# Cross-attention with a mixture of experts: x and the queries in four blocks, and the start's transfers in another order

## The chip, the cores and the metric

The kernel runs on one core of a Trainium2 chip. The metric is device time in microseconds for one execution of the whole program. The core has the engines TensorE (PE in the profile), VectorE (DVE), ScalarE (ACT), GpSimd (POOL) and SyncE (SP). Each runs its own list of instructions in order and waits for the others by semaphores. SP issues nearly all transfers; 16 DMA engines carry them out.

## What is computed

Cut to what matters; 32 sequences of 56 tokens attend to 32 contexts of 1500 rows, and a mixture of experts follows.

```python
x = x + xattn(layernorm(x), ctx, ctx, mask, Wq, Wk, Wv, Wo)
x = x + ffn(layernorm(x), gate_w, wg, wu, wd, sg, su, sd)

def xattn(query, key, value, mask, Wq, Wk, Wv, Wo):
    Q = (query @ Wq).reshape(b, 56, 4, 4, 16) / sqrt(16)   # 16 heads in 4 groups
    K = (key @ Wk).reshape(b, 1500, 4, 16)
    V = (value @ Wv).reshape(b, 1500, 4, 16)
    scores = einsum('bqghd,bkgd->bghqk', Q, K) + slope * (k - q)
    w = softmax(where(mask, scores, lowest), axis=-1)
    return einsum('bghqk,bkgd->bqghd', w, V).reshape(b, 56, 256) @ Wo
```

`ffn` chooses 6 of 32 experts for a token and adds a shared expert; the change does not touch it.

## The kernel before

Keys and queries are kept as sums of three bf16 parts. A part is cut from the fp32 value by subtraction, POOL for keys (L849 to L855), DVE for queries (L970 to L974). The parts stand on top of each other in the contracted dimension: `qst` holds six bands of 16 rows (`QBANDS`, parts 0,0,0,1,1,2) for all 16 heads and 1792 tokens, `kst[p]` the matching bands of keys of one batch, and 13 rows below (`EXTRA`, `MASKROW`) carry the position terms, the maximum and the mask. Parts reach their bands by a way through DRAM: written to `k_parts` or `q_parts` ("out"), read again into `kst` or `qst` ("back").

For each batch there is a **max pass** of 24 units `u.0` to `u.23` (PE L498 into one of two PSUM banks, DVE maximum L1026), in three thirds of the keys (`THIRD`), eight units each. Then the maxima are turned into rows of `qb` (PE L528, DVE L999), and the scores with exponentials (`st`, PE L465, ACT L705) and the sums with the values (`pv`, PE L479) follow. All batches go through one list, `ORDER`: while batch b has its scores, batch b+1 has its max pass and batch b+2 its keys and values projected (`kv.t.h`, PE L510, copied by ACT L722 and L723, turned by `vt.t`, L519). Every engine walks the same list through `part(b, ...)`, taking the entries that its flags include. PE runs strictly in that order, so an entry that waits holds all behind it.

SP's `part` does the keys' way for batch b+2, third by third: it waits for POOL's cuts, issues two writes (L361), waits for their landing (`kw_done`), and issues three reads into `kst` (L365) and a mask row (L368). `load_ctx` at its head fetches the context of batch b+3. ACT's copy of key third k waits for `kw_done` of third k-2, since `kparts` has two buffers.

**The start** runs before the loop over batches. SP issues the loads (L328 to L339), `mask_bias` and `alive_row` (L342, L343), waits, and loads `alive` (L346). `first_batch` projects and places the keys of batch 0. All of x is normalised on DVE (`layer_norm`, L946 to L961; its root on ACT, L726), turned on PE (L454), copied by ACT (L732), and projected to queries in eight steps (L565) that ACT scales (L738, L743) and DVE cuts. SP writes each half of the heads to `q_parts` (L386) and reads it back in six transfers of 16 partitions, 3584 B a run (L391). Only then comes `over_batches`, whose first two parts are the keys of batch 1 and the max pass of batch 0 by itself. POOL scales the queries of batches 0 and 1 (`take_q`, L827) when all of `qst` has come.

These lines of the start are the ones replaced:

```python
            for m in range(2):
                sync.wait_ge(q_cut, 3 * NBLK * (m + 1))
                sync.dma_start(q_parts[m], qparts[m]).then_inc(qw_done, 16)
                sync.wait_ge(qw_done, 16 * (m + 1))
                ...
        def over_batches(eng, part):
            part(-1, -1, 1, kv=True, turn=True)
            part(-1, -1, 1, nxt=True)
            part(0, 0, 0, now=True, nxt=True, turn=True, kv=True)
```

Of the kernel before, what the change touches and what calls it, by code (L numbers as in the profile page):

```python
# [19 lines left out]
ALU = mybir.AluOpType  # L20
# [28 lines left out]

THIRD = [(0, 512), (512, 512), (1024, NK - 1024)]  # L50
# [39 lines left out]
def build(nc, x_nat, x_tr, ctx_tr, mask, w_q, w_kv, w_o, gate_w, w_moe, c_ident, c_identb, c_krows,  # L90
          c_qrows, out_tr):
    ctx = ExitStack()
    with ctx:
# [3 lines left out]
        def sem(name):  # L97
# [53 lines left out]
        maskb = probs[1][:, :].bitcast(BF16)[0:B, 0:NK]  # L151
        qf = [sb(f"qf{p}", [128, BLK], F32, att) for p in range(2)]
# [8 lines left out]
        qparts = [qparts0[:, :, :],  # L161
                  attn_flat[:, 0:3 * T // 2].bitcast(BF16).rearrange("p (n t) -> p n t", n=3)]
# [44 lines left out]
        q_parts = nc.dram_tensor("q_parts", (2, 128, 3, T), BF16, kind="Internal").ap()  # L207
# [5 lines left out]
        x_in = sem("x_in")  # L213
# [19 lines left out]
        qw_done = sem("qw_done")  # L233
        qst_in = sem("qst_in")
        kvin_in = [sem("kvin_in0"), sem("kvin_in1")]
        kv_ready = sem("kv_ready")
# [53 lines left out]
        def first_batch(part):  # L290
            part(-2, -1, 0, kv=True)
# [12 lines left out]

        def included(now, nxt, turn, kv, end):

            has = {"st": now, "pv": now, "u": nxt, "qb": nxt, "mx": nxt, "qm": nxt, "kv": kv, "last": end, "o": end}
# [15 lines left out]
        def _(sync):  # L323
# [3 lines left out]

            sync.dma_start(maskin, mask).then_inc(mask_in, 16)  # L328
            sync.dma_start(xnat, x_nat.rearrange("(n p) d -> p n d", p=128)).then_inc(x_in, 16)
# [5 lines left out]
            load_kvin(1)  # L335
            sync.dma_start(qst[EXTRA:ROWS, :, :], c_qrows).then_inc(rows_in, 16)
            for dst, src in [(identb[:, :], c_identb), (wo[:, :, :], w_o),
                             (gate[:, :, :], gate_w.rearrange("(h p) n -> p h n", p=128))]:
                sync.dma_start(dst, src).then_inc(small_in, 16)  # L339

            sync.wait_ge(mask_cut, 3)
            sync.dma_start(mask_bias, maskb).then_inc(mask_out, 16)  # L342
            sync.dma_start(alive_row, some[:, :]).then_inc(mask_out, 16)  # L343
# [3 lines left out]
                .then_inc(alive_in, 16)  # L347
            def part(b, i, p, now=False, nxt=False, turn=False, kv=False, end=False):
                if now and kv:
                    load_ctx(b + 3, (p + 3) % 2)  # L350
                for t in range(3 if kv else 0):
                    k0, ks = THIRD[t]
                    k = 3 * (b + 2) + t
                    if isinstance(b, int) and b == -2 and t == 2:
                        load_ctx(2, 0)
                    sync.wait_ge(k_cut, 3 * k + 3)
                    for a, z in [(0, 1), (1, 3)]:
                        if now and a == 1:

                            sync.wait_ge(st_ready, NC * b + 4 * t + 4)  # L360
                        sync.dma_start(k_parts[p, a:z, :, k0:k0 + ks].rearrange("n r k -> r n k"),  # L361
                                       kparts[(p + t) % 2][:, a:z, 0:ks]).then_inc(kw_done, 16)
                    sync.wait_ge(kw_done, 32 * (k + 1))
                    for band, m in [(0, 3), (3, 2), (5, 1)]:
                        sync.dma_start(kst[p][band * DH:(band + m) * DH, :, k0:k0 + ks],  # L365
                                       k_parts[p, 0:m, :, k0:k0 + ks].rearrange("n (d g) k -> (n d) g k", g=G)) \
                            .then_inc(kst_in[p][t], 16)
                    sync.dma_start(kst[p][MASKROW:ROWS, :, k0:k0 + ks],  # L368
                                   row(mask_bias, b + 2)[:, k0:k0 + ks].unsqueeze(1).to_broadcast([1, G, ks])) \
                        .then_inc(kst_in[p][t], 16)  # L370

# [9 lines left out]
            first_batch(part)  # L381


            for m in range(2):
                sync.wait_ge(q_cut, 3 * NBLK * (m + 1))
                sync.dma_start(q_parts[m], qparts[m]).then_inc(qw_done, 16)  # L386
                sync.wait_ge(qw_done, 16 * (m + 1))
                if m == 1:
                    sync.dma_start(kst[1][EXTRA:MASKROW, :, :], c_krows).then_inc(rows_in, 16)
                for band, n in enumerate(QBANDS):  # L390
                    sync.dma_start(qst[band * DH:band * DH + DH, m * 8:m * 8 + 8, :],  # L391
                                   q_parts[m, :, n].rearrange("(d h) t -> d h t", h=8)).then_inc(qst_in, 16)
# [53 lines left out]
        def _(pe):  # L446
# [38 lines left out]
            def unit(b, i, n, u):  # L485
# [15 lines left out]
            def project(b, i, p, t, h):  # L501

                k0, ks = THIRD[t]
                if h == 0:
# [3 lines left out]
                    if t == 0:  # L508
# [23 lines left out]
            def part(b, i, p, now=False, nxt=False, turn=False, kv=False, end=False):  # L532
                if nxt and not now:
                    pe.wait_ge(rows_in, 48)
                for w in included(now, nxt, turn, kv, end):
# [14 lines left out]
                    elif w[0] == "last":  # L550
                        values(b - 1, (p + 1) % 2, NPV - 1)

            pe.wait_ge(wkv_in, 32)
            first_batch(part)

            for n in range(NT // 2):
                turn(xnat, n, sbk, xt_ready, xn_done, 0)
            pe.wait_ge(xt_done, NT // 2)
            pe.wait_ge(wq_in, 16)
            for m in range(2):  # L560
                for t in range(NBLK):
                    if m:
                        pe.wait_ge(q_out, 2 * (NBLK * (m - 1) + t + 1))
                    for h in range(2):
                        mm = pe.matmul(qbank[t][:, 0:BLK], wq[:, h, m * 128:m * 128 + 128],  # L565
# [627 lines left out]
```

## Time and profile before

| what | us |
|---|---|
| median of 3 runs (1312.46 to 1317.34) | 1316.66 |
| profiled execution | 1316.07 |
| its span, first to last instruction | 1314.0 |
| first unit of the max pass of batch 0 starts | 116.09 |
| first unit in the scores of batch 0 starts | 137.20 |
| first unit in the scores of batch 1 starts | 163.15 |

All times in the trace are counted from the span's start. Busy shares over the whole span say little here, since the start and the loop over batches have different limits: the start is read from its own stretch. The lists of instructions by engine give starts and durations, the chain of waits gives what released what, and the table of transfers gives the time from issue to landing.

### The profile page before, as it was taken

Reading aid. Unit: us, or ns where it says so; the run is one execution under the profiler, and the core shown is the slowest. Engines: PE = TensorE matmul, PEld = TensorE weight load, DVE = VectorE, ACT = ScalarE, POOL = GpSimd, SP = SyncE. Lnnn points to the kernel's source line nnn. Section 1 sums busy time; section 2 is a strip of 40 time slices with the busy share of each in tenths; the row PEclk is TensorE's granted clock in tenths of the full one; section 3 lists DMA queues with packets and bytes.
Section 4 is the critical chain, followed back from the end, with each engine's and each line's share of the span. In section 5 each row is a group of like instructions: output and inputs, shape, how many; then the busy total and the mean of one; then the engine's idle time right before and its main releaser. Section 6 shows DMA issues by size and latency. Waiting matters only on the chain.

```text
span 1314.0 us, 25661 instructions
## 1 busy us (share of the span) xinstructions
PE 1203.6 (92%) x8540; PEld 827.2 (63%) x8540; DVE 879.3 (67%) x1725; ACT 595.3 (45%) x978; POOL 598.8 (46%) x536
## 2 busy tenths in 40 slices
PE   3703999999999999999999999887999999999998
PEld 1301555555555555555555555446899999999997
DVE  5403688888888888888888888829454544644444
ACT  1400466666666666656666665534322222222221
POOL 2211345455454545545454554203355555455553
PEclk8855899999999999999999999997899999999999
DMA  8697254454545545454554555640423232231310
GB/s 213 167 142 111 65 146 146 128 164 130 164 123 135 158 130 161 128 164 124 135 155 131 159 130 164 241 175 1 92 58 70 53 74 49 64 84 43 85 42 28
DMA packets 87981, 155.46 MB, mean 118 GB/s; under 512 B 11293, under 2 KB 70589, under 8 KB 87133
## 3 DMA queue, kind: packets, MB, share of 16 engines
q1 hardware_dynamic: 87938, 154.89, 44.5%
q8 instruction: 27, 0.44, 0.1%
q14 instruction: 16, 0.13, 0.0%
HBM read 131.50 MB, written 23.35 MB: 118 GB/s over the span
## 4 chain that ended last, share of the span: by engine, by line
PE 81%; DVE 8%; DMA 6%; issue 2%; SPq 1%; ACT 1%; POOL 0%; DVEq 0%; POOLq 0%; ACTq 0%
PE stp L672 20%; PE sbk L498 14%; PE obk L479 11%; PE stp L465 10%; PE misc L510 10%; PE sbk L658 5%; PE misc L519 3%; DVE maxp L1026 3%; PE obk L658 2%; PE misc L658 2%; DMA q_parts<-attn 2%; PE stp L580 2%; DMA qst<-q_parts 2%; DMA alive_row<-some 2%; PE sbk L528 1%
## 5 line engine op out<-in xcount | busy, mean ns | idle before, releaser
L1026 DVE TENSOR_REDUCE maxp<-sbk 112x1 f32<-112x512 f32 (+1 forms) x768 | 491.1, 672 | 154.6 <-PE sbk L498 153.5
L705 ACT ACTIVATE probs<-stp 128x896 f32<-128x896 f32 (+1 forms) x384 | 337.7, 916 | 75.2 <-PE stp L465 73.0
L498 PE MATMUL sbk<-kst,qs 109*112 109x512 bf16 (+1 forms) x768 | 284.9, 394 | 55.0 <-POOL qs L827 46.6
L849 POOL TENSOR_TENSOR kres<-kvf,kparts 64x512 f32<-64x512 f32 (+1 forms) x96 | 108.6, 1131 | 402.8 <-ACT kvf L723 402.8
L672 PE MATMUL stp<-x2parts,wgup 128*128 128x448 f32 x1248 | 275.4, 370 | 0.7 <-issue 0.7
L672 PEld LDWEIGHTS stp<-x2parts,wgup 128*128 128x128 f32 x1248 | 236.3, 189 | 23.2 <-issue 1.1
L498 PEld LDWEIGHTS sbk<-kst,qs 109*112 109x112 bf16 x768 | 94.7, 130 | 196.7 <-DVE maxp L1026 117.7
L510 PE MATMUL misc<-kvin,wkv 128*128 128x512 f32 (+1 forms) x384 | 200.3, 606 | 15.7 <-DMA kvin<-ctx_tr 13.4
L465 PE MATMUL stp<-qb,kst 109*128 109x224 bf16 (+1 forms) x1536 | 205.5, 260 | 2.1 <-ACT probs L705 2.1
L465 PEld LDWEIGHTS stp<-qb,kst 109*128 109x128 bf16 (+1 forms) x1536 | 147.4, 100 | 72.1 <-issue 38.7
L479 PE MATMUL obk<-probs,vaug 128*32 128x224 f32 (+1 forms) x3072 | 188.9, 361 | 0.1
L810 ACT ACTIVATE silu<-stp 128x448 f32<-128x448 f32 x104 | 56.8, 546 | 284.0 <-PE stp L672 284.0
L899 POOL TENSOR_TENSOR scaled<-silu,owned 128x448 f32<-128x448 f32 x96 | 110.8, 1155 | 151.0 <-ACT silu L810 151.0
L1105 DVE TENSOR_TENSOR hid<-scaled,stp 128x448 f32<-128x448 f32 x96 | 59.6, 621 | 167.2 <-POOL scaled L899 167.2
L722 ACT CAST kparts<-misc 64x512 bf16<-64x512 f32 (+1 forms) x96 | 54.6, 568 | 202.6 <-PE misc L510 110.7
L479 PEld LDWEIGHTS obk<-probs,vaug 128*32 128x32 f32 (+1 forms) x3072 | 79.2, 109 | 70.0 <-issue 30.1
L855 POOL TENSOR_TENSOR kparts<-kres,kparts 64x512 bf16<-64x512 f32 (+1 forms) x96 | 108.4, 1129 | 7.5
L852 POOL TENSOR_TENSOR kparts<-kvf,kparts 64x512 bf16<-64x512 f32 (+1 forms) x96 | 108.5, 1130 | 0.0
L510 PEld LDWEIGHTS misc<-kvin,wkv 128*128 128x128 f32 x384 | 71.6, 194 | 30.9 <-issue 17.6
L694 ACT COPY vaug<-misc 128x256 f32<-128x256 f32 (+2 forms) x128 | 37.3, 317 | 90.1 <-PE misc L519 90.1
L884 POOL TENSOR_TENSOR wgup<-wmoe,wgup 128x512 fp32r<-128x512 f32 x52 | 67.6, 1301 | 15.0 <-ACT wgup L782 15.0
L827 POOL TENSOR_TENSOR qs<-qst,alive 109x896 bf16 (+1 forms) x32 | 53.5, 1674 | 44.3 <-DMA qst<-q_parts 44.3
(109 smaller groups left out, 1071.6 us busy)
## 6 DMA issues: line engine op xcount, KB each, us to landing
kvin<-ctx_tr SPq DMA_DIRECT2D x33, 1500.0 KB, 6.2
kst<-k_parts SPq DMA_DIRECT2D x64, 192.0 KB
owned<-shares SPq DMA_DIRECT2D x32, 336.0 KB, 5.5
k_parts<-kparts SPq DMA_DIRECT2D x64, 128.0 KB, 2.5
kst<-k_parts SPq DMA_DIRECT2D x64, 128.0 KB
owned<-shares SPq DMA_DIRECT2D x32, 224.0 KB, 4.7
kst<-k_parts SPq DMA_DIRECT2D x32, 178.5 KB
qst<-q_parts SPq DMA_DIRECT2D x12, 448.0 KB, 15.0
```

The source lines that it names most:

```text
L465: mm = pe.matmul(stp[c % 2][0:ks, g // 2, (g % 2) * 224:(g % 2) * 224 + 224], kst[p][:, g, k0:k0 + ks], qb[p][:, g * 224:g * 224 + 224], s ...
L479: mm = pe.matmul(obk[32 * g:32 * g + 32, 0:224], vaug[p][0:ks, c, g, :], probs[c % NPROB][0:ks, g * 224:g * 224 + 224], start=(c == 0), st ...
L498: pe.matmul(sbk[u % 2][0:TQ, 0:ks], qs[n][:, q * TQ:q * TQ + TQ], kst[n][:, q // 2, k0:k0 + ks], start=True, stop=True).then_inc(s_ready, 1)
L510: mm = pe.matmul(misc[:, 0:ks], wkv[:, h, :], kvin[p][:, h, k0:k0 + ks], start=(h == 0), stop=(h == 1))
L658: mm = pe.matmul(sums(s % 2)[h][:, 0:BLK], wdp[k % 2][a][:, h, :], hidp[s % 2][z][:, :], start=(k == 0 and m == 0), stop=(k == NH - 1 and ...
L672: mm = pe.matmul(stp[s % 2][:, o, 0:BLK], wgup[k % 2][a][:, 2 * o + h, :], x2p[z][:, h, t * BLK:t * BLK + BLK], start=(h == 0 and m == 0), ...
L705: nc.scalar.activation(probs[c % NPROB][0:ks, :].rearrange("k (a n) -> k a n", a=2), stp[c % 2][0:ks, :, 0:448], ACT.Exp).then_inc(exp_don ...
L849: nc.gpsimd.tensor_tensor(kres[:, 0:ts], kvf[n][0:64, 0:ts], kparts[n][:, 0, 0:ts], ALU.subtract).then_inc(k_cut, 1)
L852: nc.gpsimd.tensor_tensor(kparts[n][:, 1, 0:ts], kvf[n][0:64, 0:ts], kparts[n][:, 0, 0:ts], ALU.subtract).then_inc(k_cut, 1)
L855: nc.gpsimd.tensor_tensor(kparts[n][:, 2, 0:ts], kres[:, 0:ts], kparts[n][:, 1, 0:ts], ALU.subtract).then_inc(k_cut, 1)
L899: nc.gpsimd.tensor_tensor(scaled[s % 2][:, :], silu[s % 2][:, :], owned[u % NCB][:, j, c], ALU.mult) \
L1026: nc.vector.tensor_reduce(maxp[:, q, t:t + 1], sbk[w[1] % 2][0:TQ, 0:THIRD[t][1]], AX_X, ALU.max).then_inc(max_done, 1)
```

## The change

x is loaded, normalised, turned, projected and cut in four blocks of tokens (tiles 0 to 3, 4 to 7, 8 to 11, 12 and 13; `XGROUP`), interleaved with the keys of batch 0. The context of batch 0 is loaded in thirds. `q_parts` holds all six bands, by block: a block goes out in three transfers (each part written for every band that uses it) and comes back in two, 96 partitions and 896 B a run. The last block is turned, projected and cut within the first max pass (`x3`, `q3`, `c3` in `ORDER`), and that pass is merged with the keys of batch 1. POOL waits for the returned block 0 alone at first, and for the other three in the part of batch 1. The constant rows of `qst` come in two loads. `mask_bias` and `alive_row` are issued by ACT. SP's orders are new throughout the start. `qparts` becomes three buffers of its own.

```diff
-    last u.0 o.0 vt.2 st.0 u.1 st.1 u.2 kv.0.0 u.3 st.2 u.4 st.3 pv.0 o.1 u.5 u.6 kv.0.1 u.7 st.4 st.5 u.8 o.2
+    last u.0 o.0 vt.2 st.0 u.1 st.1 u.2 kv.0.0 u.3 st.2 u.4 x3 st.3 pv.0 o.1 u.5 u.6 kv.0.1 u.7 q3 st.4 st.5 u.8 o.2
...
-    vt.1 u.19 st.9 u.20 st.10 u.21 kv.2.0 u.22 u.23 kv.2.1 st.11 pv.4 mx qm
+    vt.1 u.19 st.9 u.20 st.10 u.21 kv.2.0 u.22 u.23 kv.2.1 st.11 pv.4 mx qm c3
...
+        qparts = [sb(f"qparts{p}", [128, 3, 2, BLK], BF16, att) for p in range(3)]
...
-        q_parts = nc.dram_tensor("q_parts", (2, 128, 3, T), BF16, kind="Internal").ap()
+        q_parts = nc.dram_tensor("q_parts", (NBLK, NBAND, 128, 2, BLK), BF16, kind="Internal").ap()
...
         def over_batches(eng, part):
-            part(-1, -1, 1, kv=True, turn=True)
-            part(-1, -1, 1, nxt=True)
             part(0, 0, 0, now=True, nxt=True, turn=True, kv=True)
...
             sync.dma_start(maskin, mask).then_inc(mask_in, 16)
...
+            load_x(0)
             sync.dma_start(ident[:, :], c_ident).then_inc(wkv_in, 16)
+            load_first(0, kvin0_in[0])
             sync.dma_start(wkv[:, :, :], w_kv.rearrange("(h p) n -> p h n", p=128)).then_inc(wkv_in, 16)
-            load_kvin(0)
             sync.dma_start(wq[:, :, :], w_q.rearrange("(h p) n -> p h n", p=128)).then_inc(wq_in, 16)
+            load_x(1)
+            load_first(1, kvin0_in[1])
+            load_first(2, kvin_in[0])
             sync.dma_start(kst[0][EXTRA:MASKROW, :, :], c_krows).then_inc(rows_in, 16)
...
+            load_rows(0, BLK, rows_in)
+            load_x(2)
+            load_x(3)
+            sync.dma_start(identb[:, :], c_identb).then_inc(identb_in, 16)
...
                 for t in range(3 if kv else 0):
...
+                    if t == 1 and not now:
+                        send_q(2 * (b + 2))
+                    send_keys(b, p, t, now)
+                    if t == 1 and not now:
+                        stack_q(b + 2)
+                    place_keys(b, p, t)
...
+            def send_q(t):
+                sync.wait_ge(q_cut, 6 * (t + 1))
+                for n in range(3):
+                    b0, nb = QBANDS.index(n), QBANDS.count(n)
+                    q = qparts[t % 3][:, n:n + 1].rearrange("r n m t -> r n (m t)")
+                    sync.dma_start(q_parts[t, b0:b0 + nb].rearrange("b r m t -> r b (m t)"),
+                                   q.to_broadcast([128, nb, 2 * BLK])).then_inc(qw_done[t], 16)
+
+            def stack_q(t):
+                sync.wait_ge(qw_done[t], 48)
+                for m in range(2):
+                    sync.dma_start(qst[0:BANDS, m * 8:m * 8 + 8, t * BLK:t * BLK + BLK],
+                                   q_parts[t, :, :, m].rearrange("b (d h) t -> (b d) h t", h=8)).then_inc(qst_in[t], 16)
+
+            part(-2, -1, 0, kv=True)
+            sync.dma_start(kst[1][EXTRA:MASKROW, :, :], c_krows).then_inc(rows1_in, 16)
+            send_q(1)
+            load_kvin(1)
+            load_ctx(2, 0)
+            part(-1, -1, 1, nxt=True, kv=True, turn=True)
+            load_rows(BLK, T, rows2_in)
+            send_q(3)
+            for dst, src in [(wo[:, :, :], w_o), (gate[:, :, :], gate_w.rearrange("(h p) n -> p h n", p=128))]:
+                sync.dma_start(dst, src).then_inc(small_in, 16)
+            stack_q(2)
+            stack_q(3)
             over_batches(sync, part)
...
+            keys(0)
+            turns(0)
+            pe.wait_ge(wq_in, 16)
+            queries(0)
+            turn_v(0, 0, 0)
+            keys(1)
+            turns(1)
+            turn_v(0, 0, 1)
+            keys(2)
+            queries(1)
+            turns(2)
+            queries(2)
+            pe.wait_ge(identb_in, 16)
+            part(-1, -1, 1, nxt=True, kv=True, turn=True)
             over_batches(pe, part)
...
+            act.wait_ge(mask_cut, 3)
+            act.dma_start(mask_bias, maskb).then_inc(mask_out, 16)
+            act.dma_start(alive_row, some[:, :]).then_inc(mask_out, 16)
...
             act.wait_ge(ones_set, 4)
...
+            root_x(0)
+            take_kv(0, 0, 0)
+            take_x(0)
+            root_x(1)
+            take_q(0)
+            take_v(0, 0, 0)
+            take_kv(0, 0, 1)
+            take_x(1)
+            take_v(0, 0, 1)
+            take_kv(0, 0, 2)
+            root_x(2)
+            take_q(1)
+            take_x(2)
+            root_x(3)
+            take_q(2)
+            part(-1, -1, 1, nxt=True, kv=True, turn=True)
             over_batches(act, part)
...
+                        if isinstance(b, int) and b == 1:
+                            pool.wait_ge(rows2_in, 16)
+                            for n in range(1, NBLK):
+                                pool.wait_ge(qst_in[n], 32)
...
+            part(-2, -1, 0, kv=True)
+            pool.wait_ge(ones_set, 4)
+            pool.wait_ge(rows_in, 32)
+            pool.wait_ge(alive_in, 16)
+            pool.wait_ge(qst_in[0], 32)
+            take_q(0, 0)
+            take_q(1, 1)
+            part(-1, -1, 1, nxt=True, kv=True, turn=True)
             over_batches(pool, part)
...
+            norm_x(0)
+            norm_x(1)
+            cut_q(0)
+            norm_x(2)
+            cut_q(1)
+            norm_x(3)
+            cut_q(2)
```

The lists show the order of the calls on each engine: `keys` and `take_kv` are a third of batch 0's keys on PE and ACT, `turns` and `take_x` a block's turn and its copy, `queries`, `take_q` and `cut_q` its projection, scaling and cut, `norm_x` and `root_x` its normalisation.

## Rows read from the trace of the kernel before

**Rows 1.** The page, busy tenths in 40 slices of the span (32.85 us each).
```profile
PE   3703999999999999999999999887999999999998
```

**Rows 2.** Stretches: us, busy and count by engine, granted PE clock, DMA share, GB/s.
```profile
3.50:8.30 4.80, 0.00 (x0) 0.00 (x0) 1.87 (x3) 0.14 (x1) 0.00 (x0) 1.00 1.09 360
54.60:58.00 3.40, 1.28 (x6) 0.70 (x6) 3.19 (x7) 1.55 (x5) 0.00 (x0) 0.99 0.97 406
92.00:113.00 21.00, 0.00 (x0) 0.00 (x0) 0.00 (x0) 0.00 (x0) 0.00 (x0) 0.50 1.05 116
137.20:163.15 25.95, 25.71 (x200) 14.96 (x201) 17.37 (x31) 15.72 (x23) 10.20 (x9) 0.88 0.14 31
163.15:186.00 22.85, 22.73 (x201) 13.49 (x201) 19.25 (x37) 14.40 (x22) 11.58 (x11) 1.00 0.52 145
```

**Rows 3.** The chain of waits, 0 to 260 us: start, us, what.
```profile
10.00 21.31 DMA alive_row<-some
...
53.90 4.91 DMA q_parts<-qparts
...
90.90 23.21 DMA qst<-q_parts
114.27 1.69 POOL qs L827
116.09 0.66 PE sbk L498
```

**Rows 4.** Waits of SP's queue, 0 to 200 us: us in total, times, longest.
```profile
SPq L365 <- DMA k_parts<-kparts: 47.5, 12, 21.7
```

**Rows 5.** PE in order of time: start, us, line, tiles, count [idle before].
```profile
13.36 3.75 PE L510 MATMUL misc<-kvin,wkv 128*128 128x512 f32 x4 [13.36 <-DMA kvin<-ctx_tr]
...
27.80 1.04 PE L454 MATMUL sbk<-ident,attn 128*128 128x128 f32 x8
...
42.54 12.29 PE L565 MATMUL stp<-attn,wq 128*128 128x448 f32 x32 [0.68 <-ACT attn L732]
...
137.20 0.64 PE L498 MATMUL sbk<-kst,qs 109*112 109x512 bf16 x1 [0.92 <-DVE qb L999]
```

**Rows 6.** DVE in order of time.
```profile
5.29 0.14 DVE L940 TENSOR_SCALAR some<-some 32x1 f32<-32x1 f32 x1
8.88 4.67 DVE L946 BATCH_NORM_STATS2 stats<-attn 128x6 f32<-128x256 f32 x14 [3.44 <-DMA attn<-x_nat]
...
16.22 7.19 DVE L960 TENSOR_SCALAR attn<-attn,mv,rstd 128x256 f32<-128x256 f32 x14
45.36 0.62 DVE L970 TENSOR_TENSOR qres<-qf,qparts 128x448 f32<-128x448 f32 x1 [21.95 <-ACT qf L743]
...
47.11 0.62 DVE L970 TENSOR_TENSOR qres<-qf,qparts 128x448 f32<-128x448 f32 x1
...
128.01 6.26 DVE L1026 TENSOR_REDUCE maxp<-sbk 112x1 f32<-112x512 f32 x9 [0.17 <-PE sbk L498]
```

**Rows 7.** ACT in order of time; the projection copied here ended at 17.11.
```profile
17.69 0.58 ACT L723 COPY kvf<-misc 128x512 f32<-128x512 f32 x1
```

**Rows 8.** POOL in order of time, one third of the keys.
```profile
62.26 1.15 POOL L849 TENSOR_TENSOR kres<-kvf,kparts 64x512 f32<-64x512 f32 x1 [22.00 <-ACT kvf L723]
...
64.60 1.15 POOL L855 TENSOR_TENSOR kparts<-kres,kparts 64x512 bf16<-64x512 f32 x1
```

**Rows 9.** SP's issues in order of time, one third of the keys.
```profile
117.54 1.17 SPq L361 DMA_DIRECT2D k_parts<-kparts  x2
120.53 1.89 SPq L365 DMA_DIRECT2D kst<-k_parts  x3
122.45 0.65 SPq L368 DMA_DIRECT2D kst<-mask_bias  x1
```

**Rows 10.** Transfers issued 0 to 200 us: count, KB each, median us to landing.
```profile
attn<-x_nat SPq DMA_DIRECT2D x1, 1792.0 KB, 7.6
...
k_parts<-kparts SPq DMA_DIRECT2D x9, 128.0 KB, 2.5
```

More of the change, by code:

```diff
@@ L210, in build @@
         shares = nc.dram_tensor("shares", (E, T), F32, kind="Internal").ap()
-        x_in = sem("x_in")
+        x_in = [sem(f"x_in{g}") for g in range(len(XGROUP))]
         wkv_in = sem("wkv_in")
@@ L232, in build @@
         q_cut = sem("q_cut")
-        qw_done = sem("qw_done")
-        qst_in = sem("qst_in")
+        qw_done = [sem(f"qw_done{t}") for t in range(NBLK)]
+        qst_in = [sem(f"qst_in{t}") for t in range(NBLK)]
+        rows1_in = sem("rows1_in")
+        rows2_in = sem("rows2_in")
+        identb_in = sem("identb_in")
         kvin_in = [sem("kvin_in0"), sem("kvin_in1")]
+        kvin0_in = [sem("kvin0_in0"), sem("kvin0_in1")]
         kv_ready = sem("kv_ready")
@@ L305, in included @@
         def included(now, nxt, turn, kv, end):
-            has = {"st": now, "pv": now, "u": nxt, "qb": nxt, "mx": nxt, "qm": nxt, "kv": kv, "last": end, "o": end}
+            has = {"st": now, "pv": now, "u": nxt, "qb": nxt, "mx": nxt, "qm": nxt, "kv": kv, "last": end, "o": end,
+                   **dict.fromkeys(("x3", "q3", "c3"), nxt and not now)}
             return [w for w in ORDER if (turn if w == ("vt", 2) else kv if w[0] == "vt" else has[w[0]])]
@@ L351, in part @@
                 for t in range(3 if kv else 0):
[L352 to L362, printed above, removed]
@@ new lines, in part, with send_keys @@
+                    send_keys(b, p, t, now)
+                    if t == 1 and not now:
+                        stack_q(b + 2)
+                    place_keys(b, p, t)
+            def send_keys(b, p, t, now):
+                k0, ks = THIRD[t]
+                k = 3 * (b + 2) + t
+                sync.wait_ge(k_cut, 3 * k + 3)
+                for a, z in [(0, 1), (1, 3)]:
+                    if now and a == 1:
+                        sync.wait_ge(st_ready, NC * b + 4 * t + 4)
+                    sync.dma_start(k_parts[p, a:z, :, k0:k0 + ks].rearrange("n r k -> r n k"),
+                                   kparts[(p + t) % 2][:, a:z, 0:ks]).then_inc(kw_done, 16)
@@ L370, in part, with place_keys @@
+            def place_keys(b, p, t):
+                k0, ks = THIRD[t]
+                k = 3 * (b + 2) + t
+                sync.wait_ge(kw_done, 32 * (k + 1))
+                for band, m in [(0, 3), (3, 2), (5, 1)]:
+                    sync.dma_start(kst[p][band * DH:(band + m) * DH, :, k0:k0 + ks],
+                                   k_parts[p, 0:m, :, k0:k0 + ks].rearrange("n (d g) k -> (n d) g k", g=G)) \
                         .then_inc(kst_in[p][t], 16)
+                sync.dma_start(kst[p][MASKROW:ROWS, :, k0:k0 + ks],
+                               row(mask_bias, b + 2)[:, k0:k0 + ks].unsqueeze(1).to_broadcast([1, G, ks])) \
+                    .then_inc(kst_in[p][t], 16)
@@ L507, in project @@
                         pe.wait_ge(v_done, 4 * b + (VSTEPS[t - 1] if t else 0))
-                    if t == 0:
+                    if isinstance(b, int) and b == 0 and t < 2:
+                        pe.wait_ge(kvin0_in[t], 16)
+                    elif t == (2 if isinstance(b, int) and b == 0 else 0):
                         pe.wait_ge(kvin_in[p], 16 * (i + 1))
@@ L722, in part @@
-                        nc.scalar.copy(kparts[n][:, 0, 0:ts], misc[0:64, 0:ts]).then_inc(kv_out, 1)
-                        nc.scalar.copy(kvf[n][:, 0:ts], misc[:, 0:ts]).then_inc(kv_out, 1)
-            act.wait_ge(var_done, 1)
-            nc.scalar.activation(std[:, 0:NT], var[:, 0:NT], ACT.Sqrt).then_inc(std_done, 1)
-            act.wait_ge(ones_set, 4)
-            first_batch(part)
-            for n in range(NT // 2):
-                act.wait_ge(xt_ready, n + 1)
-                nc.scalar.copy(xnT[:, :, n * 256:n * 256 + 256],
-                               sbk[n % 2][:, :].rearrange("p (h t) -> p h t", h=2)).then_inc(xt_done, 1)
@@ new lines, in root_x, with take_x @@
+            def root_x(g):
+                a, z = XGROUP[g]
+                act.wait_ge(var_done, g + 1)
+                nc.scalar.activation(std[:, a:z], var[:, a:z], ACT.Sqrt).then_inc(std_done, 1)
+            def take_x(g):
+                a, z = XGROUP[g]
+                for n in range(a // 2, z // 2):
+                    act.wait_ge(xt_ready, n + 1)
+                    nc.scalar.copy(xnT[:, :, n * 256:n * 256 + 256],
+                                   [obk, sbk[1]][n % 2][:, :].rearrange("p (h t) -> p h t", h=2)).then_inc(xt_done, 1)
@@ new lines, in take_q @@
+            def take_q(t):
+                for m in range(2):
+                    k = 2 * t + m
+                    act.wait_ge(q_ready, k + 1)
+                    if t >= 3 and m == 0:
+                        act.wait_ge(qw_done[t - 3], 48)
+                    nc.scalar.mul(qparts[t % 3][:, 0, m, :], qbank[k % 4][:, 0:BLK], DH ** -0.5).then_inc(q_out, 1)
+                    if k >= 2:
+                        act.wait_ge(q_cut, 3 * (k - 1))
+                    nc.scalar.mul(qf[k % 2][:, :], qbank[k % 4][:, 0:BLK], DH ** -0.5).then_inc(q_out, 1)
@@ L1039, in part @@
                         finish(b - 1, w[1])
+                    elif w[0] == "c3":
+                        cut_q(3)
+            part(-1, -1, 1, nxt=True, kv=True, turn=True)
             over_batches(dve, part)
```

152 lines of the change are left out of this document (67 added, 85 removed).

## The prediction

> **What bounds the kernel now.** I read the page's slices first. TensorE is busy to the last slice except in slices 3 and 4, 66 to 132 us [rows 1]: the body is not the question, its start is. The stretches come next. From 163 us a batch takes 22.9 us with TensorE busy 22.7 of it; batch 0 ran 137.20 to 163.15, partly at the lower clock [rows 2]. The change leaves these loops alone, so its worth is how much earlier batch 1 gets under way, given that nothing later is held up.
>
> The chain of waits says what the first 137 us are made of [rows 3]. Up to 31 us the tiny `alive_row` sits 21 us in the queue behind the loads. The queries' way to DRAM and back then runs from 53.90 to 114.27, nearly all DMA, and only then do the scaled queries of batch 0 exist and the first max pass start (116.09). That pass takes 21.1 us, to 137.20 [rows 3, 5]. SP also stood 21.7 us for a small write of keys [rows 4]: it was queued behind the returning queries. So one queue is served in order, and whatever SP issues late lands late. That second reading decides my number.
>
> **The change, part by part.** *Loads and the first block.* x lands today at 1.2 + 7.6 us [rows 10], 1 KB runs at 360 GB/s [rows 2]. Its first block of 512 KB lands at about 5; the first third of the context and `wkv`, next in the queue, at 7. Keys start near 7 instead of 13.36 [rows 5]. DVE is held by the mask until 5.4, then block 0's statistics cost 4 x 0.33. Between statistics and normalising lie 2.7 us for 14 tiles [rows 6], 1.9 for 4; but ACT's root in the middle must wait for two DMAs that ACT now issues after the mask (to about 9.4, an estimate from 0.6 to 2 us for an issue and its sequel), so normalising starts at 10.6 and ends, at 0.51 a tile, at 12.7. Two turns at 0.5 to 0.9 [rows 5] with ACT's copies: 14.3; a quarter of the 12.29 of the projections [rows 5]: 17.4. DVE normalises block 1 meanwhile (17.9), then two cuts of 1.75 (from one cut's start to the next) [rows 6]: 21.4. The other blocks follow on DVE, PE and ACT by the same prices, mostly waiting for each other's roots, and DVE is through block 2 at about 42.
>
> *The way out and back.* Before, 2.7 MB out and 5.5 MB back; after, 5.5 MB out (each part written once for every band that reads it) and 5.5 MB back, per block 1.38 MB each way. Out: the comparable row moved 406 GB/s [rows 2], so 3.7 us a block with runs six times shorter. Back: no row shows runs of 896 B into 96 partitions. One side is the return of today, 16 partitions at a time, 116 GB/s [rows 2]: 11.9 us a block. The other is the load of x, 1 KB runs into 128 partitions, 360 GB/s: 3.8 us. I take 4.9 us (360 x 96/128), because the runs are nearer to those of x in length and the partitions in number, and keep both ends.
>
> That the partitions set the rate is also a rule of the Trainium skill, SBUF — State Buffer, section "Door 1: The DMA port swizzle": partitions 0 to 15 reach 4 of 16 ports and get 104 GB/s, near the 116 of this trace. By that page 96 partitions reach all ports, the busiest with eight of them, which would be an estimate of 4.2 us a block and a total 2 us lower.
>
> *SP's order up to the first pass.* Key third 0 is projected at 7 + 3.75 [rows 5], ACT's two copies take 1.1 [rows 7], POOL's three cuts 3.5 [rows 8]: 15.4; write 1.2, landing about 2.5, placing 1.9 + 0.65 [rows 9, 10]: 21.6, just when block 0 is cut. Its write is issued by 23.4 and landed at 27; key third 1 is written by 27.7; the return is issued by 29 and landed at 34; two scalings of 1.7 [rows 3] follow, and the first unit could go at 36. DVE is not free for it before 42. Then SP places third 1 (32.6), writes third 2 (33.8, landed behind the return at 37), places it (39.5), and only now issues the constant rows, block 1's write and `load_kvin(1)` (42.3). Behind 3.7 us of block 1 and its own 3.9 the context of batch 1 lands at 50. In the merged pass `kv.0.0` stands after unit 2, so TensorE, in order, waits there from 44 to 50: this is what is late next, 14 us after the queries.
>
> *The merged pass.* It replaces 57 to 69 us (keys of batch 1, now done here) and the 21.1 us pass. 24 units took 18.2 us, 116.09 to 134.27 [rows 3, 6], at the lower clock, 0.76 each; the 21 left take 16 if keys, `x3` and `q3` fit beside them, 27 if TensorE stays cold and they do not. I take 19, near a full batch's 22.9 [rows 2], to 69; the maxima's tail costs 2.9 as before (134.27 to 137.20). Batch 0 starts at 72 against 137.20: 65 us gained. `c3` (3.5 us of DVE) is hidden up to about 1 us by units 0 and 1 and the first scores. If the order of need were all, batch 1 would start near 96.
>
> *SP after the pass.* Here the queue fills. Third 0 of batch 1 is cut at 61, placed at 67.3; block 2's write and block 1's return follow, thirds 1 and 2 are placed at 75.9 and 83.1 (needed by batch 0 at 80 and 87). Then come `load_rows` of the other 1344 columns (0.56 MB in 13 partitions; at 116 GB/s 4.8 us), block 3's write, `wo`, the returns of 2 and 3; the last waits for block 3 to be written. In the queue: rows to 88.5, block 3 to 92, `wo` to 94, returns to 99 and 103.5. Behind them, in part 0 of `over_batches`, SP issues the context of batch 3 (3.9 us, 107.5) and only then the keys of batch 2, third 0: written 109, placed and landed 113.5. ACT's copy of third 2 waits for that write, with the exponentials behind it on ACT; unit 0 of batch 1 wants these keys placed. So batch 1 starts at 113.5, not 96: 17 us of the 65 go back. Against 163.15 that is 49.6 us gained. Later SP needs 19 us of a batch's 23, so its lag closes and I add nothing.
>
> *The rest* costs nothing I can see: mask and `alive_row` on ACT's queue (no longer behind the loads) take ACT time while it waits for the variance; the constant rows of `kst1` are awaited only by batch 1; `wo` and `gate` are wanted at the end.
>
> **The sum.** The profiled execution is 1316.07 (span 1314.0 and 2.07 around it; the median of the three runs is 1316.66). 1316.07 - 49.6 = 1266.
>
> **The rivals.** *A, the queue drains in time.* If returns move like x and the pass is slower than I think, SP's lag hides in batch 0 and batch 1 starts at 96 to 98: 1249 to 1251. For it: each return would be 1.1 us shorter and batch 0 could run cold, 26 us [rows 2]. Against it: 8 MB stand in the queue after 75 us, over 20 us at any rate seen.
>
> *B, the return stays slow,* 116 GB/s although it spans 96 partitions: 7 us more for each of four blocks. Block 0's pushes the context of batch 1, block 1's is partly hidden, 2 and 3 are all before batch 2's keys: 24 us back, 1290. For it: the only rows of this very transfer. Against it: x.
>
> *C, slower.* The return costs by the run and not by the byte. Today 16 engines at 116 GB/s need 0.49 us for a run of 3584 B; at that price 96 runs per engine are 47 us a block, 42 more than I take. Three to four blocks lie on the path: 1390 to 1430. It is slower than before from the point where a block takes about 18 us, 0.19 us a run. Against it: x's 1 KB runs cost 0.05 us each.
>
> *D, DVE's and ACT's interleaving* of norms, roots and cuts delays the pass. It is at 42 against the context's 50, so 8 us of it are free; each further 5 us would cost 5: about 1271. This lies within the forecast's own spread.
>
> **How the numbers follow.** The forecast with its spread (1255 to 1278: returns between 4 and 6.5 us, pass 16 to 24) has 0.62 with D, A 0.2, B 0.13, C 0.04, anything else 0.01. The range 1247 to 1290 takes in A and B. Faster by over 0.5% (what a measurement of this kernel can tell from no change) is all of these but C and a remainder: 0.95; same 0.01; slower 0.04.
>
> **What would show it.** Right: the first unit near 42, a wait of TensorE or its weight load at the projection until about 50 for the context, batch 0 near 72, a long wait of SP for a key write and of ACT for `k_parts` near 95 to 110, batch 1 near 113. Wrong: a return over 10 us (B), a pass that waits for `qst` at 36 and beyond (B, C), no wait of ACT in batch 0 (A), or batches after the second longer than 23 us, which I leave out altogether.

## The result, and the profile after

The changed kernel takes **1282.0 us** (median of four runs, 1281.7 to 1282.8) beside 1316.7 for the kernel before: 0.975 of its time, interval 0.974 to 0.977. Its profiled execution took 1282.75 us (span 1280.9), 33.3 less than the profiled one of before. I had said 1266, in a range of 1247 to 1290. The gain is real, and it is two thirds of the one forecast.

The slices first (1 of 40 is 32.0 us): the gap of [rows 1] in slices 3 and 4 is gone from there, but a smaller one stands in slice 4, 96 to 128 us.

```profile
PE   5473999999999999999999999897999999999998
```

Stretches of the changed kernel, with the columns of [rows 2]: the return of block 0 with the keys beside it, the merged pass from the context's landing, batch 0, the wait behind it, batch 1, and a steady batch.

```profile
31.60:40.40 8.80, 6.10 (x12) 2.75 (x10) 7.81 (x22) 3.33 (x7) 0.00 (x0) 0.68 0.98 195
56.50:78.88 22.38, 18.35 (x61) 8.88 (x62) 15.16 (x29) 6.40 (x13) 8.53 (x8) 0.90 0.45 143
78.88:107.13 28.25, 24.18 (x192) 13.69 (x192) 21.52 (x37) 14.02 (x20) 10.23 (x9) 0.94 0.91 205
107.13:128.19 21.06, 0.98 (x8) 0.20 (x8) 0.00 (x0) 1.82 (x3) 3.18 (x3) 0.54 0.79 187
128.19:151.00 22.81, 22.81 (x164) 13.69 (x168) 18.09 (x32) 13.12 (x20) 8.46 (x8) 0.90 0.51 146
151.00:174.00 23.00, 22.89 (x205) 13.51 (x207) 19.32 (x39) 14.36 (x23) 11.56 (x11) 1.00 0.51 143
```

Batch 0 starts at 78.88 instead of 137.20, 58 us earlier. Then TensorE does nearly nothing for 21 us (0.98 busy in the fourth row), and batch 1 starts at 128.19 instead of 163.15: 35 us are left. The chain of waits names both halves (start, us, what).

```profile
17.39 5.69 DMA k_parts<-kparts
...
31.04 0.61 SPq L418
...
35.72 6.76 DMA k_parts<-kparts
...
47.65 8.72 DMA kvin<-ctx_tr
56.50 2.04 PE misc L554 x2
...
92.23 11.36 DMA q_parts<-qparts
...
104.20 2.96 SPq L418
107.20 3.39 SPq L404
...
111.84 11.92 DMA k_parts<-kparts
...
125.69 2.46 DMA kst<-mask_bias
128.19 0.67 PE sbk L540
```

The `alive_row` and the 23 us return of [rows 3] have left it. In their place stands SP's queue twice. Up to 56.50 TensorE waits for the context of batch 1, which SP issues only after a key write that lands behind the returning queries (the 6.76 us from 35.72). From 92 to 128 the chain follows block 3's way out for 11.36 us, and then a key write of 128 and 64 KB that takes 11.92 us (2.5 in [rows 10]), because two returned blocks and a context are ahead of it. Who waited there is one row of ACT and one of PE in order of time (last bracket: idle time before it, and what ended it):

```profile
123.85 0.55 ACT L781 CAST kparts<-misc 64x476 bf16<-64x476 f32 x1 [20.58 <-DMA k_parts<-kparts]
```
```profile
56.50 2.04 PE L554 MATMUL misc<-kvin,wkv 128*128 128x512 f32 x2 [11.89 <-DMA kvin<-ctx_tr]
```

The batches are marked by DVE's copy of the maxima (`qb<-sbk`), one a batch: here those wanted by batches 0, 1, 2 and 3, after them one every 22.9 to 23.0 us.

```profile
78.00 0.63 DVE L1111 COPY qb<-sbk 3x896 bf16<-3x896 bf16 x1 [0.65 <-PE sbk L572]
...
106.25 0.63 DVE L1111 COPY qb<-sbk 3x896 bf16<-3x896 bf16 x1 [0.65 <-PE sbk L572]
...
152.52 0.63 DVE L1111 COPY qb<-sbk 3x896 bf16<-3x896 bf16 x1 [0.65 <-PE sbk L572]
...
175.41 0.63 DVE L1111 COPY qb<-sbk 3x896 bf16<-3x896 bf16 x1 [0.65 <-PE sbk L572]
```

So the loss of 23 us lies in one place, between the second copy and the third (46.3 us instead of 23.0), and nothing is lost in the batches behind it.

### The profile page after: what moved, and what is told of

It is laid out like the page before. It is cut to its first block, busy times and chain, and to the rows that moved or that the text cites. A ratio compares the mean times of both kernels' runs of the same rounds, so it can differ in the third digit from the quotient of the medians.

```text
span 1280.9 us, 25703 instructions
## 1 busy us (share of the span) xinstructions
PE 1196.8 (93%) x8540; PEld 827.2 (65%) x8540; DVE 886.9 (69%) x1743; ACT 595.4 (46%) x981; POOL 599.1 (47%) x536
## 4 chain that ended last, share of the span: by engine, by line
PE 81%; DVE 7%; DMA 5%; SPq 3%; issue 2%; ACT 1%; POOL 1%; DVEq 0%; POOLq 0%
PE stp L741 20%; PE sbk L540 13%; PE obk L519 11%; PE misc L554 10%; PE stp L505 10%; PE sbk L727 5%; PE misc L563 3%; DMA k_parts<-kparts 3%; DVE maxp L1138 3%; PE obk L727 2%; PE misc L727 2%; PE stp L648 2%; PE sbk L572 1%; DMA q_parts<-qparts 1%; SPq L390 1%
## 5 line engine op out<-in xcount | busy, mean ns | idle before, releaser
L540 PE MATMUL sbk<-kst,qs 109*112 109x512 bf16 (+1 forms) x768 | 279.8, 388 | 16.3 <-DVE maxp L1138 7.5
L727 PE MATMUL sbk<-hidp,wdp 128*128 128x448 f32 x312 | 71.8, 366 | 1.2 <-DVE hidp L1227 1.2
```

The source lines that it names most:

```text
L540: pe.matmul(sbk[u % 2][0:TQ, 0:ks], qs[n][:, q * TQ:q * TQ + TQ], kst[n][:, q // 2, k0:k0 + ks], start=True, stop=True).then_inc(s_ready, 1)
L727: mm = pe.matmul(sums(s % 2)[h][:, 0:BLK], wdp[k % 2][a][:, h, :], hidp[s % 2][z][:, :], start=(k == 0 and m == 0), stop=(k == NH - 1 and ...
```

## The experiments

None of these kernels leaves anything out. They ran in three sets, each on a chip of its own; the kernel before took 1313.7, 1313.0 and 1317.0 us there, and 1316.7 beside the changed kernel, so 2 to 3 us between two sets say little. One theory and three rivals were open. **Theory:** SP's one queue decides, at both places; what stands ahead in it, and how many bytes, gives the time. **Rivals:** the start is bound elsewhere (DVE's and ACT's interleaving), the tail's work only shifts a wait to later batches, and, for the size of my error, something in the return itself (runs, stride, partitions) made it slower than I took it.

**One issue moved.** The load of batch 1's context goes ahead of the last placing of batch 0's keys, for which SP has to wait, and of block 1's way out.

```
 stack_q / place_keys of part:
+    if t == 2 and isinstance(b, int) and b == -2:
+        load_kvin(1)
     place_keys(b, p, t)
 ...
 send_q(1)
-load_kvin(1)
 load_ctx(2, 0)
```

> The changed kernel with one transfer moved: the context of batch 1 is issued between the write and the placing of batch 0's last key third, instead of after block 1's queries. Theory (order in the queue): TensorE's 12 us wait inside the first max pass comes only from this transfer's place; the first projection of batch 1 goes at about 46 instead of 56.5 us, batch 0 starts near 69, batch 1 near 118, the total is 1271 to 1273. Rival (volume): the queue after the pass has to carry the same bytes and is full anyway, so batch 1 stays at 126 to 128 and the total at 1280 to 1282.

Measured: 1272.1 us (1271.3 to 1273.5), 0.968 of before [0.966, 0.970], so 9.9 below the changed kernel. The chain has the load earlier, and TensorE's wait for it shrinks from 11.89 to 1.80:

```profile
36.59 10.29 DMA kvin<-ctx_tr
```
```profile
47.01 2.05 PE L555 MATMUL misc<-kvin,wkv 128*128 128x512 f32 x2 [1.80 <-DMA kvin<-ctx_tr]
```

The whole start moves by that amount (first copy of the maxima 68.14, not 78.00), so for these 9.9 us at least DVE and ACT were no limit. The 20 us wait behind batch 0 stays (ACT 20.0), only earlier.

**The tail spread over the batches.** Block 3's way out, the rows, `wo`, `gate` and the returns of blocks 2 and 3 are issued in pieces ahead of the last placing of batches 0 to 8, which are written out for it; POOL waits for the later blocks at the batches that use them.

```
+def later(b):
+    if b == 0: send_q(3, (0,))
+    elif b == 1: send_q(3, (1, 2))
+    elif b == 2: load_rows(BLK, 2 * BLK, rows2_in)
+    elif b in (3, 4): stack_q(2, (b - 3,))
+    elif b in (5, 6): stack_q(3, (b - 5,))
     ...
-load_rows(BLK, T, rows2_in)
-send_q(3)
-(wo, gate)
-stack_q(2)
-stack_q(3)
 over_batches(sync, part)
```

> The changed kernel with the transfers that SP issues after the first pass (constant rows of blocks 1 to 3, block 3's way out, wo and gate, returns of blocks 2 and 3) spread over the parts of batches 0 to 8, one behind each batch's last key write; batches 2 to 9 are written out ahead of the loop, and GpSimd waits for blocks 1 to 3 only in batches 6 and 9. Theory: these transfers stood ahead of batch 2's keys; ACT's 20 us wait for k_parts in batch 0 goes away, batch 0 starts at 79 as in the changed kernel, batch 1 near 105 instead of 128, and the low clock of batch 1 goes too: 1256 to 1258. Rival: the same bytes now delay the keys of batches 2 to 10 by 1 to 3 us each, and the total is 1266 to 1282.

Measured: 1257.8 us (1256.6 to 1259.5), 0.957 [0.955, 0.959]. The copies of the maxima show it by themselves: the second at 106.43, as in the changed kernel (106.25), and then the next a batch's length behind it.

```profile
106.43 0.63 DVE L1130 COPY qb<-sbk 3x896 bf16<-3x896 bf16 x1 [0.65 <-PE sbk L588]
...
129.40 0.63 DVE L1130 COPY qb<-sbk 3x896 bf16<-3x896 bf16 x1 [0.65 <-PE sbk L588]
```

The same bytes cost nothing when they are spread: every batch takes 22.97 us, as in the changed kernel (22.9 to 23.0), whose batches are not written out. The rival, a small loss in each batch, falls. What the burst costs in the changed kernel is therefore 24.2 us of the time.

**Both together.**

> e1 and e2 together. Theory: both waits go, batch 0 starts near 69 and batch 1 near 95, the total is 1246 to 1248. Rival: with the returns spread, another wait (the keys of batch 1, which are cut within the merged pass) holds batch 0 or batch 1 and the two gains do not add: 1253 to 1258.

Measured: 1249.4 us (1248.2 to 1250.5), 0.950 [0.949, 0.952], a little above what was expected; taken once more beside the last kernel below, 1248.0 (1247.5 to 1248.6). Against 1282.0 the first is 32.6 of the 34.1 that the two give apart, so the two waits are nearly independent.

**The wide return in the kernel before.** Is it the number of partitions that made the return of [rows 3] slow? Here the kernel before writes each part once for every band, and reads a half of the heads back in one transfer into 96 partitions, with its long runs of 3584 B.

```
-for band, n in enumerate(QBANDS):
-    sync.dma_start(qst[band * DH:band * DH + DH, m * 8:m * 8 + 8, :], q_parts[m, :, n]...)
+sync.dma_start(qst[0:BANDS, m * 8:m * 8 + 8, :], q_parts[m]...)
```

> The kernel before with only the queries' way changed: each part written for all its bands, and each half of the heads read back in one transfer of 96 partitions, 3584 B a run, instead of six of 16 partitions. Theory (partitions set the return's rate): 2.75 MB a half come back in 8 to 13 us instead of 25, the first pass starts at 86 to 98 instead of 116, the total is 1287 to 1299. Rival (runs set it, 0.49 us for 3584 B on each engine): the return stays at 24 us a half, the way out is 2 us a half longer, and the total is 1318 to 1322.

Measured: 1303.1 us (1300.7 to 1303.4), 0.991 [0.989, 0.993], 10.7 below the kernel before in the same set. That is neither forecast: the theory wanted 1299 at the most, the rival 1318 at the least. The second return (2.75 MB) in the chain, and the stretch:

```profile
85.26 15.70 DMA qst<-q_parts
```
```profile
86.00:100.50 14.50, 0.00 (x0) 0.00 (x0) 0.00 (x0) 0.00 (x0) 0.00 (x0) 0.50 0.96 204
```

15.7 us against 23.2 in [rows 3], where the theory had 8 to 13 and the rival 24. One transfer into 96 partitions is faster than six into 16, so the run alone does not set the rate; partitions and number of transfers changed together here. But 204 GB/s, with a key write of 192 KB behind the return counted in, is less than my 270 (360 x 96/128). Part of the gain went to the doubled way out, whose second half took 19.78 us to land beside the first return.

**The narrow return in the changed kernel.** The other way round: six transfers of 16 partitions in place of each one of 96.

```
-sync.dma_start(qst[0:BANDS, m * 8:m * 8 + 8, t * BLK:t * BLK + BLK], q_parts[t, :, :, m]...)
+for n in range(NBAND):
+    sync.dma_start(qst[n * DH:n * DH + DH, m * 8:m * 8 + 8, t * BLK:t * BLK + BLK], q_parts[t, n, :, m]...)
```

> The changed kernel with each block's return in twelve transfers of 16 partitions (896 B a run) instead of two of 96. Theory (partitions set the rate, whatever the run): a return moves at about 116 GB/s as in the kernel before, 12 us a block; the scaling of batch 0's queries waits 3 to 6 us longer, batch 0 starts at 82 to 90, batch 1 at 145 to 155, the total is 1298 to 1312. Rival (the run sets the rate: 896 B as in the changed kernel, so about 200 GB/s stay): only SP's ten more issues of 0.6 us per block show, 1286 to 1294.

Measured: 1291.0 us (1290.6 to 1291.6), 0.983 [0.981, 0.984], inside what the rival asked and below what the theory did. Block 0's return took 13.7 us to land (28.54 to 42.28; 9.4 in the changed kernel), and the engines moved 126 GB/s in its middle, near the 116 of [rows 2], with the DMA engines busy all the time (share 1.16), so it is not SP's issues that set it:

```profile
34.00:42.00 8.00, 3.22 (x7) 1.24 (x5) 6.24 (x20) 2.05 (x5) 0.00 (x0) 0.89 1.16 126
```

In this run the start was 2.5 us ahead, so the landing came 1.9 us later only. Behind batch 0 the last keys landed 8.0 us later (131.79 for 123.77). The issues of the burst, and a stretch in which only returns were under way:

```profile
102.49 15.37 SPq L419 DMA_DIRECT2D qst<-q_parts  x24
```
```profile
110.00:118.00 8.00, 0.00 (x0) 0.00 (x0) 0.00 (x0) 0.00 (x0) 0.00 (x0) 0.55 1.14 162
```

So both had a part of it. The theory had the rate at the start, and fell with its time: it let every block's return cost 7 us more on the path, and the burst, where 24 transfers of 112 KB went out at 0.64 us each and 162 GB/s were moved, took 8 us more for both blocks and the rest. The rival had the time, but not its reason: 200 GB/s did not stay, and the issues alone are not what showed.

**Contiguous reading.** The changed kernel's returning runs lie 1792 B apart in DRAM. Here they are written one behind the other.

```
-q_parts (NBLK, NBAND, 128, 2, BLK)
+q_parts (NBLK, 2, NBAND, 128, BLK)
```

> The changed kernel with q_parts laid out so that a return reads 688 KB in one piece from DRAM (before: 896 B out of every 1792); the way out becomes six transfers of 896 B runs. Theory (the destination's partitions set the return's rate): the return stays at about 200 GB/s and the total at 1280 to 1285. Rival (the stride in DRAM sets it): the return goes at 270 GB/s or more, 2 us less a block, 1273 to 1277.

Measured: 1283.6 us (1282.5 to 1285.3), 0.977 [0.975, 0.979]; from 31.6 to 40.0 us 200 GB/s against 195 in the changed kernel. Block 0's return landed 10.2 us after its first issue (9.4 in the changed kernel). The distance in DRAM is not it.

**The disputed cost by itself.** After the last batch nothing is in the queue. Eight pairs of transfers are added there, each waiting for the one before; this kernel was run once.

```
+for np in (128, 96, 64, 32, 16):
+    for m in range(2):
+        sync.dma_start(half[m][0:np], runs[0:np, :, m * BLK:m * BLK + BLK])
+    (wait for both)
+for np in (128, 96, 64):
+    for p in range(2):
+        sync.dma_start(into[p][0:np, 0:10 * D]..., x_nat[0:10 * np]...)
+    (wait for both)
```

> The changed kernel, with eight pairs of transfers more, each pair waiting for the one before, put on SP's queue at the end of the batches, where no other transfer runs; they fill tiles that nobody reads again, so the kernel's own time is of no interest. Five pairs carry the returning queries' runs (896 B, written to DRAM by this kernel) into 128, 96, 64, 32 and 16 partitions: 1.84, 1.38, 0.92, 0.46 and 0.23 MB. Three pairs carry 1 KB runs of x into 128, 96 and 64 partitions: 2.62, 1.97 and 1.31 MB. Theory of the prediction, the rate goes with the partitions (360 GB/s times partitions over 128): all five pairs of queries take the same time, 5.1 us and some 2 us to start, and all three of x 7.3 and some 2. Rival 1, the queries' runs cost more than those of x whatever the partitions: 200 GB/s into 128 as into 96 (9.2 and 6.9 us and some 2), while x keeps 360 into 128 and 96 (7.3 and 5.5 and some 2). Rival 2, 96 partitions are the dear number: 200 GB/s for queries and x alike into 96 (6.9 and 9.8 and some 2), 360 into 128 (5.1 and 7.3 and some 2).

The stretches from each pair's issue to the next one's: five of queries, and three of x.

```profile
805.17:813.62 8.45, 7.03 (x60) 3.66 (x52) 7.63 (x15) 4.05 (x5) 0.00 (x0) 1.00 0.69 221
813.62:821.80 8.18, 6.61 (x84) 3.93 (x84) 5.72 (x15) 4.69 (x6) 0.00 (x0) 1.00 0.76 168
821.80:829.72 7.92, 6.54 (x89) 3.75 (x90) 0.00 (x0) 6.26 (x8) 0.00 (x0) 1.00 0.58 118
829.72:834.29 4.57, 1.61 (x29) 0.78 (x22) 2.68 (x6) 0.53 (x1) 0.00 (x0) 1.00 0.42 102
834.29:838.30 4.01, 4.01 (x12) 2.10 (x11) 0.00 (x0) 0.00 (x0) 0.00 (x0) 1.00 0.22 57
838.30:848.28 9.98, 1.84 (x5) 0.57 (x3) 0.00 (x0) 0.00 (x0) 0.00 (x0) 0.70 0.84 263
848.28:859.00 10.72, 0.00 (x0) 0.00 (x0) 0.00 (x0) 0.00 (x0) 0.00 (x0) 0.50 0.83 183
859.00:867.98 8.98, 0.00 (x0) 0.00 (x0) 0.00 (x0) 0.00 (x0) 0.00 (x0) 0.50 0.73 146
```

And the middle of the transfers, where bytes flow: queries into 128, 96 and 64 partitions, x into 128, 96 and 64.

```profile
807.50:811.50 4.00, 3.08 (x27) 1.55 (x27) 3.75 (x8) 1.36 (x2) 0.00 (x0) 1.00 1.05 353
816.20:820.20 4.00, 3.07 (x39) 2.09 (x40) 3.16 (x7) 2.07 (x3) 0.00 (x0) 1.00 1.11 263
824.20:828.00 3.80, 3.17 (x40) 2.04 (x36) 0.00 (x0) 2.81 (x4) 0.00 (x0) 1.00 0.97 193
842.00:846.00 4.00, 0.00 (x0) 0.00 (x0) 0.00 (x0) 0.00 (x0) 0.00 (x0) 0.53 1.10 358
852.00:857.00 5.00, 0.00 (x0) 0.00 (x0) 0.00 (x0) 0.00 (x0) 0.00 (x0) 0.50 1.13 227
862.00:866.00 4.00, 0.00 (x0) 0.00 (x0) 0.00 (x0) 0.00 (x0) 0.00 (x0) 0.50 1.15 210
```

The rates into 128, 96 and 64 partitions are those of the theory for the queries, 353, 263 and 193 GB/s where it had 360, 270 and 180, so rival 1 falls, and rival 2, which wanted 200 into 96, with it. But 1.38 MB at 263 GB/s are 5.2 us, and the pair takes 8.18: **3.0 us pass around the bytes**, from the issue to the first of them and from the last to SP's going on (3.2 by the same sum for 128 and for 64). The sum includes the issue of the second transfer, 0.6 us. The pairs into 32 and 16 partitions, which the theory wanted as long as the others, took 4.6 and 4.0, so below 64 partitions it fails: the 0.46 MB into 32 went at 224 GB/s from 831 to 833 us, where it had 90. x does not follow it either: into 64 partitions it went at 210, into 96 at 227, below 270; why 1 KB runs do worse there than 896 B I can't say.

**One cut in pieces.** With both waits gone, batch 0 is on the path: `c3`'s six operations stand as a block ahead of its units. Here they are put between the steps of the batch.

```
-last u.0 o.0 vt.2 ... pv.0 o.1 u.5 ... mx qm c3
+last u.0 o.0 c3.0 c3.1 vt.2 ... pv.0 o.1 c3.2 u.5 ... u.8 o.2 c3.3 c3.4 ... o.3 c3.5 u.16 ... mx qm
```

> e5 with the cut of the last query block (six DVE instructions, 3.5 us) taken from the end of the first max pass and spread over the part of batch 0. Theory: the cut is what makes batch 0 last 28.2 us instead of the 26.0 of the kernel before; it is 26.0 to 26.5 here, and the total 1247, 2 us below e5. Rival (batch 0 is long for its cold clock and the load of the exponential table alone): no change within 0.5 us.

Beside it, on the same chip, ran the kernel with both edits once more:

> e5 again, as the reference for the next run: 1249 within 1.5.

Measured: 1245.75 us (1245.5 to 1246.1), 0.948 [0.947, 0.950], 2.2 below the same kernel with the block on the same chip, as expected, and the fastest here; the rival, no change, falls. From copy to copy of the maxima batch 0 takes 24.72 instead of 29.5 (28.2 in the first run with both edits), at the full clock:

```profile
66.30:91.02 24.72, 22.97 (x192) 13.12 (x196) 21.05 (x38) 15.73 (x23) 12.10 (x11) 1.00 0.74 189
```

The same batch with the block ran at a granted clock of 0.83:

```profile
68.00:96.00 28.00, 24.86 (x192) 13.50 (x190) 20.04 (x36) 15.12 (x21) 10.48 (x10) 0.83 0.57 149
```

So part of the 4.8 us can be the clock, which no run here separates from the block; 2.2 of them are left at the end. The kernel is 36.3 us below the change that was to be judged.

## Why the prediction was right, and where it was short

The direction and the mechanism held: the start bounded the kernel, the queries' way was shortened, and SP's queue gave back a part behind batch 0. The size did not: 1282.0 lies above the forecast's own spread (1255 to 1278), and it is inside the range only because that reached to 1290 for rival B, which is not what happened. That much was luck. The steps, in us from the start (issues by their end):

| step | forecast | measured |
|---|---|---|
| block 0's way out issued | 23.4 | 27.84 |
| its return issued | 29 | 32.34 |
| its return landed | 34 | 40.4 |
| write of key third 2 landed | 37 | 42.48 |
| first unit | 42 | 42.26 |
| context of batch 1 issued | 42.3 | 48.88 |
| context landed, TensorE goes on | 50 | 56.50 |
| merged pass from there to batch 0 | 22 | 22.4 |
| batch 0 starts | 72 | 78.88 |
| keys of batch 1 all placed, tail begins | 83.1 | 90.2 |
| batch 1 starts | 113.5 | 128.19 |

**Right:** TensorE's wait for `kvin` in the merged pass, the length of that pass, the wait of ACT for `k_parts` behind batch 0, and that batches 2 and on keep their 23 us. The first unit's 42 was right for the wrong reason: I had DVE as the last to come (its cuts did end at 42.59), but what released TensorE was POOL, and POOL's row shows the return.

```profile
40.43 3.69 POOL L927 TENSOR_TENSOR qs<-qst,alive 109x896 bf16<-109x896 bf16 x2 [10.83 <-DMA qst<-q_parts]
```

**Short, before batch 0 (6.9 us).** 3.3 of it were there when the return was issued: the keys were projected at 8.34 instead of 7, and the first key write landed after 5.69, not 2.5, behind the first loads (`identb`, issued at 8.68, landed at 22.5). The return gave 3.1 more. I had let it land 4.9 us after its issue, from 360 x 96/128 GB/s; the division gives 5.1 for 1.38 MB (and 3.4, not 3.7, for the way out at 406). The rate was right to 3% when it runs alone; what the step left out is most of the 3.0 us around it, of which it had only the 1.3 us of the issues. That was to be read ahead: the 1792 KB of [rows 10] took 7.6 us to land, while [rows 2] has them at 360 GB/s, which is 5.1 us; the other 2.5 are the same cost. In the kernel 384 KB of key thirds, 1.5 us at 263 GB/s, shared the queue: 5.2 + 3.0 + 1.5 is 9.7, an estimate, and 9.4 were measured from the first issue (31.04 to 40.4). Of the prediction's two prices for a block's bytes alone, 4.9 and 4.2 us, the first is the nearer to 5.2. The last 0.5 came with the context's own way and the pass.

The Trainium skill states such a cost (SBUF — State Buffer, section "The DMA setup-cost knee"): every transfer pays a roughly fixed 2 us that does not grow with its bytes. The runs agree that there is one, and have it at 3.0 us for a pair of 1.38 MB (the second issue included) and 2.5 for x.

**Short, behind batch 0 (7.8 us more).** Here the start of a transfer is hidden, as others are ahead of it, and the rate is what failed. From the first issue of the tail to the landing of the keys it took 33.6 us (90.22 to 123.77), where my steps had 25.9 (83.1 to 109). In all but the first 2 us of it the DMA engines were busy (share 0.94) and moved 220 GB/s, so 6.9 MB; about as much in 25.9 us would have been 268 GB/s.

```profile
92.23:123.77 31.54, 14.29 (x131) 7.93 (x122) 11.52 (x23) 7.14 (x11) 8.00 (x7) 0.76 0.94 220
```

The rate is not even. It was 150 GB/s up to 97.5, with the rows into 13 partitions at the head of the queue, 349 from 98.5 to 103.6 under block 3's way out and `wo`, and 202 to 233 from there to 117 under the returns, for which my steps had some 290 (2.75 MB in 9.5 us). From 103.6 to the keys' landing are 20.2 us where I had 15, so most of the loss is there. SP's issues themselves grew long in it (start, us from the first to the last of a row's issues):

```profile
90.22 0.88 SPq L334 DMA_DIRECT2D qst<-c_qrows  x1
91.14 2.67 SPq L412 DMA_DIRECT2D q_parts<-qparts  x3
...
96.30 5.34 SPq L418 DMA_DIRECT2D qst<-q_parts  x2
...
103.61 3.55 SPq L418 DMA_DIRECT2D qst<-q_parts  x2
107.20 3.39 SPq L404 DMA_DIRECT2D kvin<-ctx_tr  x1
110.64 1.90 SPq L382 DMA_DIRECT2D k_parts<-kparts  x2
```

The two returns of block 2 took 5.34 us, the two of block 3, after 2.0 us of waiting for its way out, 3.55, and the context behind them 3.39; block 0's two took 1.30 and the steady loop's context 0.40. My steps had no row for that; whether it cost anything beside the rate is not shown, as the engines stayed busy. I gave back 17 us for this burst; spreading it bought 24.2, and that is its price in the kernel as it is.

**Left out (2.2 us).** I let batch 1 run at its old pace. After 21 us with TensorE idle it ran at a granted clock of 0.90, and from its first unit to the next copy of the maxima took 24.3 us; before, at 1.00 [rows 2], 163.15 to 185.24, 22.1.

```profile
185.24 0.63 DVE L999 COPY qb<-sbk 3x896 bf16<-3x896 bf16 x1 [0.65 <-PE sbk L528]
```

The sum: 6.9 + 7.8 + 2.2 is 16.9, of which 0.6 come back later; 49.6 - 16.3 is the 33.3 us of the profiled executions.

**`c3`.** I had it at up to 1 us. TensorE stood 3.46 us for it:

```profile
84.16 0.42 PE L540 MATMUL sbk<-kst,qs 109*112 109x512 bf16 x1 [3.46 <-DVE maxp L1138]
```

No run takes it out of the changed kernel alone, where the queue held batch 1 longer anyway; with the queue cleared, spreading it was worth 2.2.

**The rivals.** A, the queue drains in time, needed the opposite of what was seen; it is what the spread tail makes of the kernel, 1258 with the late context and 1249 without. B had a return at 116 GB/s, which did not show (263 alone, 202 to 233 in the burst); that the narrow return gave 1291, near its 1290, is chance, as B priced it at 24 us and it cost 9. C's price of a run is far off: 896 B runs went at 353 GB/s into 128 partitions and 263 into 96. D did not show: when the context came 10 us earlier, the whole start did.

**Not settled:** why runs of 3584 B into 96 partitions went at 204 GB/s while 896 B went at 263, and why the returns in the burst stay at 202 to 233.

## What to carry to other kernels

Where one queue is served in order, price a transfer by all that is issued ahead of it, and move what nobody wants soon behind the small writes that somebody waits for: the same 5.2 MB cost 24 us as a burst and nothing spread over nine batches. Price a single transfer on the path as a fixed part (2.5 to 3 us here) and bytes by rate; behind a burst, price the bytes at the rate of the burst (220 GB/s here) and not at the best one. When a wait goes, look for what it was hiding: with the queue clear, the block of cuts was worth 2.2 us.

## What the runs showed of the hardware

SP's issue of one transfer, 0.4 to 0.7 us for most of them, grew to 3.39 us behind the burst's returns of 672 KB (and to 4.29 for one of them). So SP itself was held, and with it all that it would have waited for or issued next; that a full queue held it is the likely reading, but no run here counts what a queue takes. The 24 small issues of 112 KB were not held: 0.6 us each. The rate of a read went with the partitions for 896 B runs into 128, 96 and 64 of them (353, 263 and 193 GB/s), while the time of a pair was nearly the same for all three (8.45, 8.18, 7.92 us): with 96 partitions or 64 in place of 128 fewer bytes took as long. Into 32 and 16 this no longer held (4.6 and 4.0 us).
